# A decoder layer on one core: weight halves staged in places of their own, the output weights split inside the first batch, the second batch's input loaded behind the weights

## The chip, the core and the metric

The kernel runs on one core of one Trainium2 chip. The metric is device microseconds for one execution, lower is better. Five engines matter: TensorE (PE in the rows, its weight loads PEld), VectorE (DVE), ScalarE (ACT), GpSimd (POOL) and SyncE (SP), which here only issues DMAs. A `q` behind an engine's name (SPq) is its instruction queue: the row is the issue of a DMA. Each engine works through its own instructions in program order and waits on semaphores for the others.

## The reference, cut to what matters

The input x is 16 batches of 256 tokens with 512 features. Three blocks follow each other, each added to x: attention with 16 heads and a position penalty (ALiBi), a gated long convolution with ctx_2048 as key and value, and a mixture of 8 experts, two for each token.

```python
x = x + _L0_attn_ref(_layernorm(x), Wq, bq, Wk, bk, Wv, bv, Wo, bo, slopes)
x = x + _L0_xattn_ref(ctx_2048, ctx_2048, _layernorm(x), ssm_kernel, D, 8)
x = x + _L0_ffn_ref(_layernorm(x), router_gate, expert_gate_up, expert_down)

# inside the attention
q = (x @ Wq.T + bq) * scaling          # k and v alike
scores = q k' + slopes * -|i - j|
probs = softmax(scores)
return (probs v) @ Wo.T + bo
```

## The kernel before, in words

Only the start of the attention block is touched. Its matmuls must be nearly exact in float32, so each weight matrix (`wq`, `wk`, `wv`, `wo`) is split into a rounded part `hi` and a remainder `lo`. The 512 rows of a matrix come in two halves of 512 KB. A half is loaded by SP into a staging tile, ScalarE copies it into `hi` (`split_hi`, L920, a count on `w_hi_ready`), and VectorE subtracts `hi` from the staging tile into `lo` (`split_lo`, L754, a count on `w_ready`). Before the change there are two staging tiles, `w_in0` and `w_in1`, for eight halves, so the DMA of half n (L309, for `wo` four DMAs in L306) waits until half n-2 has been split.

The first batch is prepared ahead of the loop, the *prologue*. VectorE takes the statistics of the batch's x (`token_stats`, L600 and L605), GpSimd works out 1/sqrt(variance) in a chain of 14 tiny operations (`rstd_of`, L33 to L45), VectorE normalises (`normalise`, L609), TensorE transposes (L436), and the result is split into `xn_t_hi` (ScalarE, L811) and `xn_t_lo` (VectorE, L616). TensorE then projects: queries (L457, 48 matmuls), keys (L457, 48), values (L466, 24). Each projection is written to PSUM in two halves and taken out by ScalarE (`keep_q_hi` L829, `keep_k_hi` L843, `keep_v` L816) and then VectorE (`keep_q_lo` L626, `keep_k_lo` L635). The next projection may overwrite a half only when both are done (`q_kept`, `k_kept`). SP copies the four parts into `q_stack` and `k_stack` (L324), three DMAs for each of four groups of heads and each of the two; a group's scores wait for its six. SP's queue is written in one fixed order: the x loads, the weights, the table `row_table`, and then the stacks.

A *step* handles one batch in 16 slots, one for each head. In slot h TensorE does the scores of head h+2 (L519), a piece of a projection of the next batch, and the transposes of the probabilities of head h (L530). VectorE forms scores plus penalty and their maximum (`score_max`, L654) and the penalty itself (`head_alibi`, L643); ScalarE the exponentials (L853) and, for most heads, the copy of the transposed probabilities (L863). After four heads comes `pv` (L548). The same step prepares batch n+1 on TensorE, while statistics and normalisation are those of batch n+2. The first step therefore finds batch 1 already normalised: the prologue does statistics, inverse root and normalisation for batches 0 and 1. The output projection of batch 0, the first reader of `wo`, runs in the second step (slots 11 and 12).

GpSimd, after the two inverse roots, adds the output bias to x (`add_output_bias`, L389, writes `x_mid`), first in slot 1 of the first step. In the prologue every engine's order is that of the code.

## Time and profile before

| | us |
|---|---|
| median of 3 runs (1698.08 to 1701.9) | 1699.89 |
| profiled execution: time | 1701.08 |
| profiled execution: span, first to last instruction | 1699.4 |
| PE busy in the span | 1492.0 (88%) |
| DVE busy in the span | 1142.3 (67%) |
| ACT busy in the span | 672.0 (40%) |
| POOL busy in the span | 712.8 (42%) |

Times inside the program are microseconds from the span's start. An engine's busy share is an average over stages with different limits. In the page's picture of the span in 40 equal slices, PE is busy 5, 8 and then 9 tenths or more in the first three: the low share is in the first slice, which holds the prologue.

### The profile page before, as it was taken

The page shows a single profiled execution, that of the slowest core. Times are in us where ns is not written, and L with a number is a line of the kernel's source. Part 1 is how long each engine was busy: PE and PEld are TensorE (multiplying, and loading weights), DVE is VectorE, ACT ScalarE, POOL GpSimd, SP SyncE. Part 2 cuts the span into 40 slices and gives each one's busy share as a digit, 9 for nine tenths or more (in the row PEclk, how much of TensorE's full clock was granted, in tenths as well). Part 3 has the DMA queues.
Part 4 walks back from the last instruction along what each step waited for, and adds up shares of the span by engine and source line. Part 5 has one row for each costly group of instructions (what it writes and reads, how often), then busy time and mean ns, then how long its engine had stood idle before and what let it go on. Part 6 is the DMA issues. An engine that isn't in the chain of part 4 may idle for free. (4 is left out here: it accounts for less than half of the span.)

```text
span 1699.4 us, 34312 instructions
## 1 busy us (share of the span) xinstructions
PE 1492.0 (88%) x8665; PEld 1189.4 (70%) x8666; DVE 1142.3 (67%) x3594; ACT 672.0 (40%) x1818; POOL 712.8 (42%) x1162
## 2 busy tenths in 40 slices
PE   5899999999999999779897899876761999999997
PEld 4788888888888888566665666656760776677765
DVE  4777777777777777669999999997654223223232
ACT  3777777777767777610000100001331223332232
POOL 2011111111111110158887288861767355545553
PEclk9999999999999999999999899995555999999999
DMA  5544434343434343641113011104896455555552
GB/s 163 130 109 108 101 98 101 90 108 87 107 82 103 90 105 88 233 154 49 43 49 137 17 46 49 43 18 155 191 248 131 80 102 95 97 99 100 99 100 47
DMA packets 89774, 172.21 MB, mean 101 GB/s; under 512 B 26384, under 2 KB 26384, under 8 KB 88656
## 3 DMA queue, kind: packets, MB, share of 16 engines
q1 hardware_dynamic: 63584, 122.46, 27.3%
q0 software_dynamic: 18176, 35.80, 11.8%
q10 hardware_dynamic: 7920, 12.93, 3.0%
q8 instruction: 30, 0.49, 0.1%
q14 instruction: 64, 0.52, 0.1%
HBM read 78.10 MB, written 44.79 MB: 72 GB/s over the span
## 5 line engine op out<-in xcount | busy, mean ns | idle before, releaser
L1097 PE MATMUL ps_y<-pairs,taps 128*128 128x288 f32 x1280 | 324.5, 410 | 35.4 <-DVE prods L1170 32.1
L1097 PEld LDWEIGHTS ps_y<-pairs,taps 128*128 128x128 f32 x1280 | 238.6, 190 | 120.8 <-POOL pairs L1041 41.6
L853 ACT ACTIVATE probs<-neg_scores,neg_max 128x256 f32<-128x256 f32 x512 | 255.2, 505 | 25.9 <-DVE neg_max L654 25.9
L1170 DVE TENSOR_TENSOR prods<-ps_y,q_g 128x224 f32<-128x224 f32 (+7 forms) x960 | 251.4, 404 | 17.7 <-issue 8.0
L654 DVE CUSTOM_DVE_ANT_0 neg_scores<-ps_scores,alibi 128x256 f32<-128x256 f32 x512 | 194.9, 418 | 90.4 <-PE ps_scores L519 61.9
L1041 POOL TENSOR_TENSOR pairs<-ctx_g 128x32 f32 (+11 forms) x512 | 215.7, 459 | 42.4 <-PE ps_y L1097 32.0
L1533 POOL DMA_INDIRECT out<-y_row,back x72 | 113.2, 1572 | 174.9 <-DMA out<-y_row,back 140.6
L863 ACT ACTIVATE probs_t<-ps_probs_t 128x512 f32<-128x512 f32 x208 | 124.0, 596 | 130.4 <-PE ps_probs_t L530 130.4
L530 PE MATMUL ps_probs_t<-ident,probs 128*128 128x128 f32 x1024 | 159.3, 280 | 8.7 <-ACT probs L853 8.7
L403 POOL COPY inv_wide<-inv_sum 128x512 f32<-128x512 f32 x32 | 20.6, 672 | 318.7 <-DVE inv_sum L670 318.7
L1920 DVE TENSOR_TENSOR st_lo<-ps_x,st_hi 128x512 fp32r<-128x512 f32 x72 | 49.8, 692 | 145.8 <-ACT st_hi L1711 145.8
L530 PEld LDWEIGHTS ps_probs_t<-ident,probs 128*128 128x128 f32 x1024 | 124.4, 144 | 22.5 <-ACT probs L853 9.2
L1642 PE MATMUL ps_down<-w_down,hidden_t 128*128 x288 | 135.3, 592 | 0.6 <-DVE hidden_t L1910 0.6
L519 PE MATMUL ps_scores<-k_stack,q_stack 96*128 96x256 f32 x512 | 128.4, 334 | 6.2 <-DVE wo_lo L754 4.0
L1050 POOL TENSOR_TENSOR prods<-prods 128x512 f32<-128x512 f32 x64 | 98.6, 1541 | 65.1 <-DVE prods L1170 65.1
L1622 PE MATMUL ps_gu<-w_gu_hi,st_hi 128*128 x288 | 121.1, 420 | 0.2 <-DVE st_lo L1920 0.2
L1622 PE MATMUL ps_gu<-w_gu_hi,st_lo 128*128 x288 | 115.2, 400 | 0.0
L1622 PE MATMUL ps_gu<-w_gu_lo,st_hi 128*128 x288 | 114.3, 397 | 0.0
L643 DVE TENSOR_SCALAR alibi<-dist_neg,slope_scaled 128x384 f32<-128x384 f32 x256 | 111.4, 435 | 0.0
L1176 DVE TENSOR_REDUCE q_g<-prods 128x1536 f32 (+1 forms) x64 | 110.7, 1729 | 0.6 <-POOL prods L1050 0.6
L1697 ACT ACTIVATE xt_c<-ps_x 128x512 f32<-128x512 f32 x32 | 19.1, 597 | 231.8 <-DVE xn_c L1755 205.3
L1914 DVE TENSOR_TENSOR hidden<-ps_gu,silu_g 128x256 f32<-128x256 f32 x72 | 30.6, 425 | 114.2 <-ACT silu_g L1718 114.2
(190 smaller groups left out, 3232.6 us busy)
## 6 DMA issues: line engine op xcount, KB each, us to landing
q_stack<-q_hi SPq DMA_DIRECT2D x128, 128.0 KB, 2.3
k_stack<-k_hi SPq DMA_DIRECT2D x128, 128.0 KB, 2.3
taps<-kernel_pad SPq DMA_DIRECT2D x64, 256.0 KB, 3.1
x_in<-in_x SPq DMA_DIRECT2D x16, 512.0 KB, 3.6
q_stack<-q_lo SPq DMA_DIRECT2D x64, 128.0 KB, 2.3
k_stack<-k_lo SPq DMA_DIRECT2D x64, 128.0 KB, 2.3
x_rows<-x_mid SPq DMA_DIRECT2D x16, 512.0 KB, 3.0
ctx_g<-in_ctx_t SPq DMA_DIRECT2D x2, 4096.0 KB, 12.2
```

Of the source, the lines that this page charges most:

```text
L519: last = pe.matmul(ps_scores[h % 2][:, tt, :], q_stack[:, r, c, tt * P:tt * P + P], k_stack[:, r, c, :], start=True, stop=True)
L530: last = pe.transpose(ps_probs_t[h % 2][:, jt, tt * P:tt * P + P], probs[h % 2][:, tt, jt * P:jt * P + P], ident[:])
L643: dve.tensor_scalar(alibi[h % 2][:], dist_neg[:], slope_scaled[:, HEADS[h]:HEADS[h] + 1], None, ALU.mult).then_inc(alibi_ready, 1)
L654: last = dve.tensor_tensor_reduce(neg_scores[h % 2][:, tt, :], ps_scores[h % 2][:, tt, :], alibi[h % 2][:, P - P * tt:P - P * tt + T], -Q_ ...
L853: last = act.activation(probs[h % 2][:, tt, :], neg_scores[h % 2][:, tt, :], ACT.Exp, bias=neg_max[par][:, h, tt:tt + 1], scale=-1.0, accu ...
L863: act.activation(probs_t[h % (2 * HPC)][:], ps_probs_t[h % 2][:], ACT.Copy).then_inc(probs_t_kept[h % 2], 1)
L1041: last = pool.tensor_tensor(pairs[par][:, :, :, col:col + n], head_of(ctx_g, k * 2 + par, i, n), head_of(ctx_g, k * 2 + par, j, n), ALU.mult)
L1097: last = pe.matmul(ps_y[par][:, lc, 0:GB * PAIRS], taps[r][:, block_cols:block_cols + P], pairs[par][:, mc, :, :], start=(mc == 0), stop=( ...
L1170: last = dve.tensor_tensor(prods[par][:, :, :, to:to + n, term], y[:, :, :, col:col + n], head_of(q_g, own, q_from, n), ALU.mult)
L1533: pool.indirect_dma_start(out=out_rows, out_offset=bass.IndirectOffsetOnAxis(ap=back[r][:, 0:1], axis=0), in_=y_row[r % BUFS][:], in_offse ...
L1622: last = pe.matmul(ps_gu[:, r % 2, :], st[r % 2][x_part][:, c, :], w_gu[w_part][:, ds(e, 1), c, :].rearrange("p o f -> p (o f)"), start=(c ...
L1642: last = pe.matmul(ps_down[:, r % 2, :], hidden_t[r % 2][:, c, :], w_down[:, ds(e, 1), c, :].rearrange("p o f -> p (o f)"), start=(c == 0) ...
```

## The change

There are now eight load semaphores, one for each half, and eight staging places that are tiles not yet in use at that time: `w_in0`, `w_in1` for `wq`, `inv_wide` and `x_mid1` for `wk`, `w_in0`, `w_in1` again for `wv` (these two wait for the split of `wq`), `o_norm` and `inv_b` for `wo`. SP's queue has x of batch 1 behind the value weights. ScalarE's and VectorE's splits of `wo` move out of the prologue into slots 3 and 5, and 4 and 6, of the first step. On VectorE the statistics of batch 1 move from before the first split to behind that of `wv`, their normalisation to the end of the prologue, and the splits of `wk` behind the small constants. TensorE's wait for all eight splits moves from the first scores to the first output projection; GpSimd's first bias sum and ScalarE's first `inv_b` get waits that protect the staged weights.

```diff
-            w_load = [sem(f"w_in_load{i}") for i in range(WEIGHT_BUFS)]
+            w_load = [sem(f"w_in_load{i}") for i in range(8)]
...
+            staged = [w_in[0][:], w_in[1][:], inv_wide[:], x_mid[1][:], w_in[0][:], w_in[1][:],
+                      one_tile(o_norm), one_tile(inv_b)]
+            WO_HI_SLOTS, WO_LO_SLOTS = (3, 5), (4, 6)
...
                 load_x(0, 0)
-                load_x(0, 1)
...
-                        if n >= WEIGHT_BUFS:
-
-                            sp.wait_ge(w_ready, n + 1 - WEIGHT_BUFS)
...
+                    if src is wv_t:
+
+                        sp.wait_ge(w_ready, half + 1)
...
+                    if n == 5:
+                        load_x(0, 1)
...
-                    if not (isinstance(k, int) and k == 0):
+                    if isinstance(k, int) and k == 0:
+
+                        pool.wait_ge(w_ready, 4)
+                    else:
...
                 def output_rows(k, par, tt, piece, keys_after):
                     if piece == 0:
+                        if is_first(k, par):
+                            pe.wait_ge(w_ready, 8)
...
                     v_rows(0, 0, n // 2, n % 2, False)
-                pe.wait_ge(w_ready, 8)
                 scores(0, 0, 0)
...
+                        if not has_before and h in WO_LO_SLOTS:
+                            split_lo(6 + WO_LO_SLOTS.index(h))
...
-                for tt in range(TT):
-                    token_stats(0, 1, tt)
                 split_lo(0)
                 split_lo(1)
                 keep_t_lo(0, 0)
-                for tt in range(TT):
-                    normalise(0, 1, tt)
-                split_lo(2)
-                split_lo(3)
...
+                split_lo(2)
+                split_lo(3)
                 for half in range(2):
                     keep_q_lo(0, 0, half)
                 split_lo(4)
                 split_lo(5)
+                for tt in range(TT):
+                    token_stats(0, 1, tt)
                 for half in range(2):
                     keep_k_lo(0, 0, half)
-                split_lo(6)
-                split_lo(7)
+                for tt in range(TT):
+                    normalise(0, 1, tt)
...
+                        if is_first(k, par):
+                            act.wait_ge(w_ready, 8)
                         act.activation(inv_b[:, 2 * half:2 * half + 2, :], ps_proj[:, half, :], ACT.Copy)\
...
+                        if not has_before and h in WO_HI_SLOTS:
+                            split_hi(6 + WO_HI_SLOTS.index(h))
...
-                split_hi(6)
-                split_hi(7)
                 exponentials(0, 0, 0)
 
-                act.wait_ge(w_ready, 8)
+                act.wait_ge(w_ready, 6)
```

SP's queue at the start of the program, before the change. A row is one DMA or several alike: line, destination and source, size, and the semaphore it waits on.

```order
L287 DMA x_in<-in_x 128x2x512 x2
L309 DMA w_in<-in_wq_t 128x2x512 x2
L309 DMA w_in<-in_wk_t 128x2x512 [waits w_ready] x2
L309 DMA w_in<-in_wv_t 128x2x512 [waits w_ready] x2
L306 DMA w_in<-in_wo_t 32x2x512 [waits w_ready]
L306 DMA w_in<-in_wo_t 32x2x512 x3
L306 DMA w_in<-in_wo_t 32x2x512 [waits w_ready]
L306 DMA w_in<-in_wo_t 32x2x512 x3
L314 DMA row_table<-free_rows 128x1056 [waits free_row_step]
L324 DMA q_stack<-q_hi 32x1024 [waits q_kept]
```

The same queue after the change.

```order
L295 DMA x_in<-in_x 128x2x512
L315 DMA w_in<-in_wq_t 128x2x512 x2
L315 DMA inv_wide<-in_wk_t 128x2x512
L315 DMA x_mid<-in_wk_t 128x2x512
L315 DMA w_in<-in_wv_t 128x2x512 [waits w_ready] x2
L295 DMA x_in<-in_x 128x2x512
L312 DMA o_norm<-in_wo_t 32x2x512 x4
L312 DMA inv_b<-in_wo_t 32x2x512 x4
L319 DMA row_table<-free_rows 128x1056 [waits free_row_step]
L329 DMA q_stack<-q_hi 32x1024 [waits q_kept]
```

Of the eight halves' transfers only those of `wv` still wait, each for a split of `wq`; those of `wo` have no wait of their own.

VectorE in the prologue before the change, from the normalisation of batch 0 to the first penalties.

```order
L609 TENSOR_SCALAR xn<-x_in,moments,rstd 128x512 [waits rstd_ready] x2
L600 BN_STATS stats<-x_in 128x6 [waits x_load1] x2
L754 TENSOR_TENSOR wq_lo<-w_in,wq_hi 128x1024 [waits w_hi_ready] x2
L616 TENSOR_TENSOR xn_t_lo<-ps_proj,xn_t_hi 128x512 [waits xt_kept] x2
L609 TENSOR_SCALAR xn<-x_in,moments,rstd 128x512 [waits rstd_ready] x2
L754 TENSOR_TENSOR wk_lo<-w_in,wk_hi 128x1024 [waits w_hi_ready] x2
L769 CAST dist<-dist_i 128x384 [waits small_load,consts]
L626 SCALAR_TENSOR_TENSOR q_lo<-ps_proj,bq_col,q_hi 128x256 [waits q_kept] x4
L754 TENSOR_TENSOR wv_lo<-w_in,wv_hi 128x1024 [waits w_hi_ready] x2
L635 SCALAR_TENSOR_TENSOR k_lo<-ps_proj,bk_col,k_hi 128x256 [waits k_kept] x4
L754 TENSOR_TENSOR wo_lo<-w_in,wo_hi 128x1024 [waits w_hi_ready] x2
L643 TENSOR_SCALAR alibi<-dist_neg,slope_scaled 128x384 [waits alibi_step]
```

And after it, from the normalisation of batch 0 as well.

```order
L618 TENSOR_SCALAR xn<-x_in,moments,rstd 128x512 [waits rstd_ready] x2
L720 TENSOR_TENSOR wq_lo<-w_in,wq_hi 128x1024 [waits w_hi_ready] x2
L625 TENSOR_TENSOR xn_t_lo<-ps_proj,xn_t_hi 128x512 [waits xt_kept] x2
L772 CAST dist<-dist_i 128x384 [waits small_load,consts]
L720 TENSOR_TENSOR wk_lo<-inv_wide,wk_hi 128x1024 [waits w_hi_ready]
L720 TENSOR_TENSOR wk_lo<-x_mid,wk_hi 128x1024 [waits w_hi_ready]
L635 SCALAR_TENSOR_TENSOR q_lo<-ps_proj,bq_col,q_hi 128x256 [waits q_kept] x4
L720 TENSOR_TENSOR wv_lo<-w_in,wv_hi 128x1024 [waits w_hi_ready] x2
L609 BN_STATS stats<-x_in 128x6 [waits x_load1] x2
L644 SCALAR_TENSOR_TENSOR k_lo<-ps_proj,bk_col,k_hi 128x256 [waits k_kept] x4
L618 TENSOR_SCALAR xn<-x_in,moments,rstd 128x512 [waits rstd_ready] x2
L652 TENSOR_SCALAR alibi<-dist_neg,slope_scaled 128x384 [waits alibi_step]
```

The statistics of batch 1 (rows on `x_load1`) now stand between the splits of `wv` and the remainders of the keys; the normalisation, which waits for GpSimd's inverse root of these statistics, is the last large piece before the penalties.

VectorE in slots 4 to 6 of the first step after the change; the rows without `wo_lo` are those of before.

```order
L652 TENSOR_SCALAR alibi<-dist_neg,slope_scaled 128x384 [waits max_ready]
L720 TENSOR_TENSOR wo_lo<-o_norm,wo_hi 128x1024 [waits w_hi_ready]
L663 ISA neg_scores,neg_max<-ps_scores,alibi 128x256 [waits scores_ready,probs_ready,alibi_ready]
L663 ISA neg_max 128x1
L663 ISA neg_scores,neg_max<-ps_scores,alibi 128x256
L663 ISA neg_max 128x1
L652 TENSOR_SCALAR alibi<-dist_neg,slope_scaled 128x384 [waits max_ready]
L635 SCALAR_TENSOR_TENSOR q_lo<-ps_proj,bq_col,q_hi 128x256 [waits q_kept] x2
```

Each `wo_lo` stands behind a penalty and ahead of the next score work of its engine.

## Rows read from the trace of the kernel before

**Rows 1.** Windows: length, each engine's busy us (x), clock, DMA share, GB/s.

```profile
28.93:36.26 7.33, 7.33 (x48) 7.33 (x49) 4.33 (x6) 3.63 (x6) 0.00 (x0) 0.77 0.48 148
36.26:45.92 9.66, 5.63 (x27) 4.33 (x25) 3.39 (x5) 3.92 (x6) 0.00 (x0) 1.00 0.99 250
45.92:51.18 5.26, 4.67 (x20) 4.38 (x21) 4.21 (x17) 2.78 (x10) 0.00 (x0) 0.52 0.90 211
51.18:86.00 34.82, 32.06 (x259) 27.87 (x259) 24.32 (x92) 26.37 (x84) 2.96 (x14) 0.98 0.46 111
```

**Rows 2.** Timeline (start us, us, work): first statistics, POOL's inverse root.

```profile
4.36 1.29 DVE L600 BATCH_NORM_STATS2 stats<-x_in 128x6 f32<-128x512 f32 x2 [4.36 <-DMA x_in<-in_x]
...
6.25 0.23 POOL L33 TENSOR_SCALAR var_eps<-moments 128x2 f32<-128x2 f32 x1 [2.60 <-DVE moments L605]
...
11.44 1.00 DVE L609 TENSOR_SCALAR xn<-x_in,moments,rstd 128x512 f32<-128x512 f32 x2 [5.40 <-POOL rstd L45]
```

**Rows 3.** Timeline of VectorE and the first projection.

```profile
12.35 1.28 DVE L600 BATCH_NORM_STATS2 stats<-x_in 128x6 f32<-128x512 f32 x2
...
13.94 2.33 DVE L754 TENSOR_TENSOR wq_lo<-w_in,wq_hi 128x1024 fp32r<-128x1024 f32 x2
...
16.19 0.68 DVE L616 TENSOR_TENSOR xn_t_lo<-ps_proj,xn_t_hi 128x512 fp32r<-128x512 f32 x1
...
18.44 0.55 PE L457 MATMUL ps_proj<-xn_t_hi,wq_hi 128*128 128x256 f32 x1 [3.91 <-DVE xn_t_lo L616]
```

**Rows 4.** Timeline: the query projection and ScalarE's first copies.

```profile
22.20 0.28 PE L457 MATMUL ps_proj<-xn_t_hi,wq_lo 128*128 128x256 f32 x1
...
23.30 0.84 ACT L829 ACTIVATE q_hi<-ps_proj,bq_col 128x256 fp32r<-128x256 f32 x2 [1.71 <-PE ps_proj L457]
```

**Rows 5.** Timeline: POOL's second root and bias sum beside VectorE.

```profile
14.22 0.99 POOL L33 TENSOR_SCALAR var_eps<-moments 128x2 f32<-128x2 f32 x1 [2.82 <-DVE moments L605]
...
21.21 2.72 POOL L389 TENSOR_TENSOR x_mid<-x_in,bo_row 128x512 f32<-128x512 f32 x2
21.28 2.93 DVE L609 TENSOR_SCALAR xn<-x_in,moments,rstd 128x512 f32<-128x512 f32 x2 [2.99 <-POOL rstd L45]
...
24.13 1.21 DVE L754 TENSOR_TENSOR wk_lo<-w_in,wk_hi 128x1024 fp32r<-128x1024 f32 x1
```

**Rows 6.** Timeline: from the query to the key projection.

```profile
27.80 0.98 DVE L626 SCALAR_TENSOR_TENSOR q_lo<-ps_proj,bq_col,q_hi 128x256 fp32r<-128x256 f32 x2
28.88 0.84 ACT L829 ACTIVATE q_hi<-ps_proj,bq_col 128x256 fp32r<-128x256 f32 x2 [4.74 <-DVE q_lo L626]
...
28.93 0.46 PE L457 MATMUL ps_proj<-xn_t_hi,wk_hi 128*128 128x256 f32 x1 [2.85 <-DVE q_lo L626]
...
29.75 1.00 DVE L626 SCALAR_TENSOR_TENSOR q_lo<-ps_proj,bq_col,q_hi 128x256 fp32r<-128x256 f32 x2 [0.97 <-ACT q_hi L829]
```

**Rows 7.** Timeline: output weights' split to the first maximum.

```profile
42.42 1.99 ACT L920 ACTIVATE wo_hi<-w_in 128x1024 fp32r<-128x1024 f32 x2
...
43.50 2.36 DVE L754 TENSOR_TENSOR wo_lo<-w_in,wo_hi 128x1024 fp32r<-128x1024 f32 x2 [5.16 <-ACT wo_hi L920]
...
45.92 1.09 PE L519 MATMUL ps_scores<-k_stack,q_stack 96*128 96x256 f32 x4 [4.03 <-DVE wo_lo L754]
...
46.77 0.42 DVE L654 CUSTOM_DVE_ANT_0 neg_scores<-ps_scores,alibi 128x256 f32<-128x256 f32 x1 [0.24 <-PE ps_scores L519]
```

**Rows 8.** SP's last DMA of the first key stack; landing times.

```profile
42.34 0.60 SPq L324 DMA_DIRECT2D k_stack<-k_lo  x1
...
DMA to landing us min/median/max: 2.3/2.7/3.2
```

**Rows 9.** TensorE's waits, 48 to 90 us; two timeline rows.

```profile
PE ps_probs_t L530 <- ACT probs L853: 1.4, 2, 1.0
...
55.87 0.60 ACT L863 ACTIVATE probs_t<-ps_probs_t 128x512 f32<-128x512 f32 x1 [0.42 <-PE ps_probs_t L530]
...
57.87 1.07 PE L548 MATMUL ps_o<-probs_t,v 128*32 128x256 f32 x16
```

More of the change, by code:

```diff
@@ L265, in is_first, with one_tile @@
                 return isinstance(k, int) and k == 0 and par == 0 and h < 2
+            def one_tile(quarters):
+                return quarters[:].rearrange("p r t -> p (r t)").rearrange("p (c f) -> p c f", f=E)
+            halves = [(w, half) for w in (wq, wk, wv, wo) for half in range(2)]
+            staged = [w_in[0][:], w_in[1][:], inv_wide[:], x_mid[1][:], w_in[0][:], w_in[1][:],
+                      one_tile(o_norm), one_tile(inv_b)]
+            WO_HI_SLOTS, WO_LO_SLOTS = (3, 5), (4, 6)
             def steps(eng, emit):
@@ L383, in add_output_bias @@
                     wait_apart(pool, x_load[par], k * 16 + 16, passed)
[L384 removed]
+                    if isinstance(k, int) and k == 0:
+                        pool.wait_ge(w_ready, 4)
+                    else:
                         wait_apart(pool, x1_stored[par], k * 16, passed)
@@ L705, in x1_statistics, with split_lo @@
                     dve.tensor_copy(all_moments[:, ds(b * TT, TT), :], x1_moments_of[:]).then_inc(x1_moments, 1)
+                def split_lo(n):
+                    w, half = halves[n]
+                    dve.wait_ge(w_hi_ready, n + 1)
+                    dve.tensor_tensor(w[1][:, 2 * half:2 * half + 2, :], staged[n],
+                                      w[0][:, 2 * half:2 * half + 2, :], ALU.subtract).then_inc(w_ready, 1)
                 def step(k, par, has_before, has_after, has_after_next):
@@ L747, in _ @@
                     normalise(0, 0, tt)
-                halves = [(w, half) for w in (wq, wk, wv, wo) for half in range(2)]
-                def split_lo(n):
-                    w, half = halves[n]
-                    dve.wait_ge(w_hi_ready, n + 1)
-                    dve.tensor_tensor(w[1][:, 2 * half:2 * half + 2, :], w_in[n % WEIGHT_BUFS][:],
-                                      w[0][:, 2 * half:2 * half + 2, :], ALU.subtract).then_inc(w_ready, 1)
-                for tt in range(TT):
-                    token_stats(0, 1, tt)
                 split_lo(0)
@@ L913, in _ @@
                 act.dma_start(kernel_row[:, P:], ssm_kernel).then_inc(small_load, 16)
-                halves = [(w, half) for w in (wq, wk, wv, wo) for half in range(2)]
-                def split_hi(n):
-                    w, half = halves[n]
-                    act.wait_ge(w_load[n % WEIGHT_BUFS], n // WEIGHT_BUFS * 16 + (EC * 16 if w is wo else 16))
-                    act.activation(w[0][:, 2 * half:2 * half + 2, :], w_in[n % WEIGHT_BUFS][:], ACT.Copy)\
-                        .then_inc(w_hi_ready, 1)
                 split_hi(0)
```

25 lines of the change are left out of this document (12 added, 13 removed).

## The prediction

> **What bounds the kernel now.** I read the page first, then the prologue by stages, then its timeline engine by engine. The change lies in the first 51 us and the first step. From there on TensorE sets the pace: in the first step it is busy 32.06 of 34.82 us, ScalarE 26.37 and VectorE 24.32 [rows 1], and its waits for ScalarE's exponentials sum to 1.4 us [rows 9]. Whatever the prologue loses or saves should therefore arrive at the end one to one, if the first step stays as long as it is.
>
> In the prologue TensorE waits for others. The reader is to see four things. The first projection starts at 18.44, 2.25 us after VectorE's first `xn_t_lo` at 16.19, which stood behind the statistics of batch 1 and the split of `wq` [rows 3]. The keys start at 28.93 after 2.85 us idle, because the queries' remainders ran only at 27.80, behind a slow normalisation of batch 1, the split of `wk` and the constants [rows 5, 6]. The first scores start at 45.92 after 4.03 us idle, released by the last `wo_lo` [rows 7]. And the transfers of the stacks go through a DMA system that is 0.99 busy from 36.26 to 45.92 [rows 1], when the output weights, the table and both stacks come at once.
>
> **The change part by part.** I follow the chain through the new order, with durations from the rows.
>
> Start. The first batch's chain (statistics, POOL's root, normalised at 11.44 to 12.4 [rows 2]) is as before. VectorE then had 1.59 us of batch 1's statistics (12.35 to 13.94 [rows 3]) ahead of the split; they go. The projection starts at 18.44 - 1.59 = 16.85. The `wq` halves land earlier too, which nobody needs.
>
> Queries. They last from 18.44 to 28.93 - 2.85 = 26.08, so 7.64 us: to 22.20 the matmuls follow each other at 0.22 us (half clock), then 31 of them at (26.08 - 22.20)/31, about 0.125 [rows 4, 6]. They end at 24.5. ScalarE's first `q_hi` comes 4.86 us after the start (23.30 - 18.44), at 21.7; the remainders 0.87 later (29.75 - 28.88), to 23.6 [rows 4, 6]. VectorE is there in time: `xn_t_lo` ends about 16.6, the constants take 1.4 (27.80 less the end of the split, 24.13 + 2 x 1.21, rounded up), and `wk`, loaded at once and no longer behind the split of `wq`, is split by 18.0 + 2.4 = 20.4 [rows 5]. So nothing holds the keys at 24.5, and the 2.85 us idle go.
>
> Keys. At full clock 48 matmuls take about 5.9 us against 7.33 now, when the clock had fallen to 0.77 of full in the mean after the idle time [rows 1]. They end near 30.3. ScalarE: `q_hi` 24.6 to 25.5, `wv_hi` twice to 27.5 (1.99 for two [rows 7]), first `k_hi` 27.5 to 28.4. VectorE: `q_lo` to 26.5, `wv_lo` from 26.6 to 29.0 (2.36 for two), then the statistics of batch 1, 1.59, to 30.6. Only then the first `k_lo`, to 31.6: this is the price of the move, 2.3 us behind the 28.3 at which ScalarE was ready. Queued behind it are ScalarE's second `k_hi` (31.7), the second `k_lo` (32.6 to 33.6) and TensorE's values, which start at 31.7. They take 5.63 [rows 1] and end at 37.3. This bound is 4.6 us earlier than before, when they ended at 45.92 - 4.03 = 41.9 [rows 7].
>
> Stacks. SP needs about 0.6 us for each DMA [rows 8]: the 12 behind the split of `wq` (at 14.7) are issued by about 22, the query stacks of two groups (from 26.6) by about 30. It issues the first key stack at 33.7. Its third DMA ends 1.8 us later (42.94 at the latest row; each takes 0.60 [rows 8]) and lands 2.3 to 3.2 us after that. I take the median 2.7, so 38.2. That is the bound of the first scores: 7.7 us earlier.
>
> Batch 1's normalisation. This is what comes late next. GpSimd's root starts 1.89 us after the statistics did (6.25 - 4.36) and takes 5.19 (11.44 - 6.25) [rows 2]: from 29.0 to 36.1. Beside VectorE's `wq_lo` the same chain took 21.21 - 14.22 = 7.0 [rows 5], the upper bound. I take 5.2, since beside it now run `k_lo` and idle time. The normalisation then runs with GpSimd's bias sum, as it did at 21.28: 2.93 us instead of 1.00 alone [rows 2, 5], to 39.0. The two penalties take about 0.7 (45.86 to 46.77 less 0.24), and the first maximum starts at 39.9. Before it was 46.77 [rows 7]. Both other bounds lie ahead of it (scores from 38.2 are out by 39), so the difference is 46.77 - 39.9 = **6.9 us**.
>
> SBUF — State Buffer, § Who interferes with whom, in the Trainium skill, says that a VectorE instruction holds up GpSimd's reads when it has two inputs in SBUF, and does not with one. By it the chain beside `k_lo`, which reads PSUM and one SBUF tile, takes the 5.2; were it wrong here, 7.0 and a gain of 5.1.
>
> First step. ScalarE gets 1.99 and VectorE 2.36 us more in slots 3 to 6. ScalarE has 8.5 and VectorE 10.5 us free in the step [rows 1]. The tightest place I see is the first `pv`: ScalarE's copy runs at 55.87 and `pv` starts at 57.87 [rows 9]; a copy pushed by half a split (1.0 us, of which 0.42 was idle time before it) ends at 57.1. I cost it at 0. Without cover it would cost at most 1.99 + 2.36 = 4.4. The new waits of POOL (`w_ready` 4 at 20.4, POOL comes at 36), of TensorE and of ScalarE (8 splits, tens of us early) cost nothing.
>
> Clock. Before the keys the clock fell after 2.85 us idle, and it was 0.52 from 45.92 to 51.18 after 4.03 us [rows 1, 6, 7]. New idle times are about 1.4 us ahead of the values and some 1.6 us between the second scores and the third. At half clock the values would take up to 7.3 instead of 5.6 and the scores begin at 39.0, still within the maximum's 39.9. But the slow stretch at the start of the queries, 3.76 us now, may be longer when they start earlier: with 5.3 us, the stretch from 45.92 to 51.18, 0.8 us more, and the whole chain with it. I take 0.5 of this off: a gain of **6.4 us**. TensorE: Matmul & The Clock Gate, § What's actually happening, in the Trainium skill, reports that the number of slow matmuls at a kernel's start differs from run to run; one profile here can't show that.
>
> Sum: span 1699.4 - 6.4 = 1693.0. The profiled execution took 1701.08, so 1.7 lies around its span, and it stands 1.2 above the median of the runs. On the median: 1699.89 - 6.4 = 1693.5. A difference under 0.2% (3.4 us) can't be told from none.
>
> **The rivals.**
> 1. *The splits of `wo` are not hidden.* For it: they stand in program order ahead of exponentials and maxima that TensorE waits for, and it already waited twice there. Against: both engines have some 9 us free. Price 4.4, gain 2.0, time 1697.9.
> 2. *Clock or GpSimd.* The root takes 7.0, or the slow clock reaches into the next projection (half of 3.8 us more): each takes 1.8 or so. Gain 4.6 to 5.1, with both 3 to 3.5. Time 1695 to 1696.5.
> 3. *The change removes a wait that wasn't the last.* The first key stack before had landed at 42.94 + 2.7 = 45.6, only 0.3 ahead of the release by `wo_lo`. If the stack's transfers kept their time, because SP's queue stayed full, the gain would be 0.3: 1699.6. Against: the queue ahead of them is empty from 31 on and `k_kept` comes 4.7 us earlier.
> 4. *Slower.* Batch 1's x now lies behind seven transfers, and VectorE, in order, stands at its statistics with the keys' remainders, values and scores behind it. It is issued at about 15.3 and wanted at 29.0. A landing later than that costs one for one: beyond 35.4 the gain is gone, beyond 38.8 it is slower by over 0.2%, 1703.3. Against: x of batch 0 was there by 4.36, and a landing so late would need nearly 20 us in the queue, where the worst row here has 3.2 [rows 2, 8].
> 5. *More gain.* If the normalisation is not slowed, the stack's 38.2 binds: gain up to 8, 1691.9.
>
> **How the numbers follow.** Likeliest, gain 5.2 to 8: 0.70 (own range 1691.9 to 1694.7), rival 5 within it. Rival 2: 0.13. Rival 1: 0.10. Rival 3: 0.04. Rival 4: 0.03. Faster by over 0.2% takes the first and nearly all of rival 2 and a bit of rival 1 (partly hidden): 0.84. Same: 0.13. Slower: 0.03. The range leaves out the ends of the last three and some of the spread of medians, 3.8 us over three runs: 1690.5 to 1697.5.
>
> **What would show it.** Right: the first projection near 16.9 (VectorE going from `xn` straight to `wq_lo`), keys following the queries without idle time and at full clock, the first `k_lo` near 30.6 behind `bn_stats`, the first maximum near 39.9 released by the penalty, not by the scores; TensorE's waits in the first step no longer than before; every later stage earlier by the same 6 to 7 us. Wrong: TensorE idle before `pv` or the transposes in slots 4 to 7; a long first wait of `stats` on `x_in`; a slow clock through the values and into the next queries.

## The result, and the profile after

| | before | after |
|---|---|---|
| median of 6 runs, us | 1699.34 (1696.95 to 1701.9) | 1691.4 (1691.0 to 1693.35) |
| profiled execution, us | 1701.08 | 1691.31 |
| its span, us | 1699.4 | 1689.6 |

The ratio is 0.9956 with the interval 0.9943 to 0.9969, which is 7.5 us less (5.3 to 9.7). The change is faster by more than 0.2%; 1693.5 was predicted.

The page after shows the same work and nearly the same busy times: TensorE 1491.3 us, VectorE 1140.6, ScalarE 672.0. The gain is idle time that went. I read the prologue first, in the windows that answer to [rows 1]. Columns as there: length, busy us (count) of TensorE's matmuls, its weight loads, VectorE, ScalarE and GpSimd, the granted clock, the DMA share, GB/s.

```profile
16.95:25.32 8.37, 8.37 (x48) 8.37 (x49) 4.41 (x9) 1.86 (x4) 0.00 (x0) 1.00 1.04 254
25.32:32.34 7.02, 5.93 (x51) 5.75 (x49) 5.57 (x10) 3.64 (x7) 0.47 (x3) 1.00 0.57 155
32.34:38.00 5.66, 5.66 (x25) 4.40 (x25) 1.88 (x3) 1.38 (x3) 3.25 (x13) 1.00 0.56 129
38.00:46.84 8.84, 3.68 (x27) 3.07 (x26) 7.61 (x25) 5.26 (x17) 1.69 (x2) 0.99 0.91 207
46.84:50.09 3.25, 3.25 (x16) 3.25 (x16) 3.07 (x13) 3.25 (x10) 0.00 (x0) 0.51 0.62 190
50.09:80.29 30.20, 29.17 (x245) 25.50 (x244) 22.54 (x78) 23.78 (x74) 2.97 (x14) 1.00 0.37 83
```

The rows are, in order, the queries, the keys, the values, the first scores up to a wait of the first step, a stretch at half clock, and the rest of that step. The clock column is a mean over samples. In the first window it reads 1.00 although the queries begin slowly: the timeline has the matmuls about 0.22 us apart up to 22.63 and about half of that behind it.

Next TensorE's timeline at the places that answer to [rows 3, 6, 7].

```profile
16.95 0.55 PE L465 MATMUL ps_proj<-xn_t_hi,wq_hi 128*128 128x256 f32 x1 [2.35 <-DVE xn_t_lo L625]
...
25.32 0.28 PE L465 MATMUL ps_proj<-xn_t_hi,wk_hi 128*128 128x256 f32 x1
...
32.34 0.47 PE L474 MATMUL ps_proj<-wv_hi,xn_t_hi 128*128 128x512 f32 x1 [1.09 <-DVE k_lo L644]
...
38.00 0.74 PE L529 MATMUL ps_scores<-k_stack,q_stack 96*128 96x256 f32 x4
```

The keys follow the queries with nothing in brackets, so with no idle time; before, 2.85 us stood there. And VectorE's and GpSimd's, from the first `k_lo` to the first maximum:

```profile
31.22 0.97 DVE L644 SCALAR_TENSOR_TENSOR k_lo<-ps_proj,bk_col,k_hi 128x256 fp32r<-128x256 f32 x2
31.50 0.22 POOL L33 TENSOR_SCALAR var_eps<-moments 128x2 f32<-128x2 f32 x1 [20.02 <-DVE moments L614]
...
35.70 0.20 POOL L39 TENSOR_TENSOR newton<-var_eps,rstd 128x2 f32<-128x2 f32 x1 [0.56 <-POOL rstd L45]
...
37.00 2.69 POOL L397 TENSOR_TENSOR x_mid<-x_in,bo_row 128x512 f32<-128x512 f32 x2
37.08 2.89 DVE L618 TENSOR_SCALAR xn<-x_in,moments,rstd 128x512 f32<-128x512 f32 x2 [2.92 <-POOL rstd L45]
39.90 0.74 DVE L652 TENSOR_SCALAR alibi<-dist_neg,slope_scaled 128x384 f32<-128x384 f32 x2
40.56 0.41 DVE L663 CUSTOM_DVE_ANT_0 neg_scores<-ps_scores,alibi 128x256 f32<-128x256 f32 x1
```

The last thing the first maximum waits for is batch 1's normalisation: TensorE began the scores at 38.00, the maximum comes 2.56 us later, behind normalisation and penalties.

How far each point of the program has moved against the kernel before, in the profiled executions, is read from the starts of the same instructions in both timelines:

| point | before | after | difference |
|---|---|---|---|
| first maximum | 46.77 | 40.56 | -6.2 |
| first `pv` | 57.87 | 53.09 | -4.8 |
| end of the first step (reciprocal of `row_sum`) | 86.63 | 80.29 | -6.3 |
| a reciprocal in the middle of the attention | 341.28 | 335.04 | -6.2 |
| first `xn_c`, start of the routing stage | 1159.57 | 1153.26 | -6.3 |
| first `st_lo` behind that stage | 1314.41 | 1304.59 | -9.8 |

From there the 9.8 us stay to the end. In this pair of executions the change is worth 6.3 us, all won by the first maximum, and another 3.5 came in the routing stage, where no instruction was changed. Against the second execution of the kernel before (`e0`, below) it is 6.4 us at the first maximum, 5.5 at the first step's end and 6.0 at the routing stage.

### The profile page after: what moved, and what is told of

The parts are those of the page before. It is cut to its first block and busy times, and to the rows that moved or that the text cites. A ratio compares the mean times of both kernels' runs of the same rounds, so it can differ in the third digit from the quotient of the medians.

```text
span 1689.6 us, 34313 instructions
## 1 busy us (share of the span) xinstructions
PE 1491.3 (88%) x8665; PEld 1188.0 (70%) x8666; DVE 1140.6 (68%) x3594; ACT 672.0 (40%) x1818; POOL 710.5 (42%) x1162
## 3 DMA queue, kind: packets, MB, share of 16 engines
q1 hardware_dynamic: 63584, 122.46, 27.2%
## 5 line engine op out<-in xcount | busy, mean ns | idle before, releaser
L1920 DVE TENSOR_TENSOR hidden<-ps_gu,silu_g 128x256 f32<-128x256 f32 x72 | 30.6, 425 | 114.3 <-ACT silu_g L1724 114.3
```

## The experiments

Ten kernels. `e8` starts from the kernel before, the others from the one after. The table gives the starts in the profiled execution; "queries" is the length of that projection. Medians and ratios are against the kernel before on the same chip, whose medians were 1698.75 (`e1` to `e3`), 1697.29 (`e4` to `e7`) and 1698.73 (`e8` to `e10`). `e0` has one run. Each expectation explains the letters of its theories.

| | projection | queries | keys | scores | first maximum | first `pv` | first step's end | median us | ratio |
|---|---|---|---|---|---|---|---|---|---|
| before | 18.44 | 7.64 | 28.93 | 45.92 | 46.77 | 57.87 | 86.63 | 1699.34 | |
| after | 16.95 | 8.37 | 25.32 | 38.00 | 40.56 | 53.09 | 80.29 | 1691.4 | 0.9956 |
| e0 | 18.60 | | 29.11 | 45.93 | 46.92 | 58.03 | 85.75 | 1697.05 | |
| e1 | 18.58 | 7.4 | 27.17 | 38.71 | 39.40 | 52.02 | 79.42 | 1692.83 | 0.9956 [0.9939, 0.9973] |
| e2 | 16.98 | 8.0 | 25.00 | 37.65 | 42.48 | 55.33 | 82.53 | 1695.31 | 0.9966 [0.9950, 0.9983] |
| e3 | 16.79 | 7.34 | 24.13 | 38.55 | 39.34 | 50.44 | 77.74 | 1691.75 | 0.9957 [0.9941, 0.9973] |
| e4 | 16.93 | 7.5 | 24.47 | 37.13 | 37.83 | 50.74 | 79.07 | 1690.25 | 0.9960 [0.9946, 0.9974] |
| e5 | 17.02 | 7.6 | 24.61 | 36.08 | 36.77 | 47.87 | 76.28 | 1689.34 | 0.9950 [0.9935, 0.9966] |
| e6 | 16.88 | 8.3 | 25.14 | 36.61 | 37.31 | 51.16 | 78.75 | 1691.32 | 0.9960 [0.9947, 0.9974] |
| e7 | 16.83 | 5.82 | 22.65 | 35.31 | 37.88 | 50.50 | 77.59 | 1687.63 | 0.9939 [0.9921, 0.9956] |
| e8 | 18.46 | | 28.97 | 42.17 | 42.86 | 55.50 | 83.94 | 1695.41 | 0.9985 [0.9969, 1.0001] |
| e9 | 17.02 | 6.1 | 23.15 | 34.69 | 35.39 | 46.50 | 73.69 | 1687.53 | 0.9935 [0.9915, 0.9954] |
| e10 | 17.01 | 6.1 | 23.15 | 34.68 | 35.38 | 46.50 | 73.69 | 1686.27 | 0.9924 [0.9904, 0.9944] |

The intervals of the ratios are 4 to 7 us wide, so single microseconds are read from the starts, not from the medians.

### e0_before: the kernel before, once more

No edit. It asks whether the 3.5 us of the routing stage belong to the change.

> The kernel before, unchanged, profiled a second time. In the first pair of profiles the changed kernel is 6.2 us ahead at the first maximum, 6.3 ahead at the start of every later step and of the routing stage, and then 9.8 ahead behind the routing stage. Theory A (the routing stage, bound by DMAs, takes a few us more or less from run to run): the prologue's landmarks repeat within 0.3 us (first maximum 46.8, second step's reciprocal 86.6), and the length from the first xn_rows work at 1159.6 to the first st_lo at 1314.4 (154.8 us) differs from the first profile by over 1 us. Rival B (the change itself shortens the routing stage): it is 154.8 again within 0.5.

One row of windows for each execution, first `xn_c` to first `st_lo`: before, after, and this one.

```profile
1159.57:1314.41 154.84, 84.44 (x432) 81.36 (x433) 90.70 (x305) 37.11 (x57) 94.57 (x104) 0.50 0.83 196
```
```profile
1153.26:1304.59 151.33, 84.69 (x432) 81.45 (x433) 90.25 (x305) 36.91 (x57) 92.62 (x104) 0.50 0.82 201
```
```profile
1159.27:1310.11 150.84, 84.38 (x431) 81.30 (x432) 90.20 (x306) 37.12 (x57) 95.24 (x104) 0.50 0.83 201
```

The same code as before took 4.0 us less, with equal busy times and the DMA share at 0.83. Over all 13 profiled executions of this study the stage took 150.84 to 156.13 us (kernel after 151.33, `e5` 156.13), without order by kernel. The 3.5 us are within the spread between executions, and nothing ties them to the change. The stretch ahead of it, from the first step's end to the first `xn_c`, varies too, by less: 1072.1 to 1075.3 us. The first step's end came at 85.75 instead of 86.63, more than was expected: the kernel before waited 1.3 us there for a DMA (`k_stack<-k_lo`), this execution 0.3.

### e1_x1_first: batch 1 stays at its old place

```diff
                 load_x(0, 0)
+                load_x(0, 1)
...
-                    if n == 5:
-                        load_x(0, 1)
...
+                for tt in range(TT):
+                    token_stats(0, 1, tt)
                 split_lo(0)
                 split_lo(1)
                 keep_t_lo(0, 0)
+                for tt in range(TT):
+                    normalise(0, 1, tt)
...
-                for tt in range(TT):
-                    token_stats(0, 1, tt)
...
-                for tt in range(TT):
-                    normalise(0, 1, tt)
```

> The changed kernel with batch 1 put back: x of batch 1 is loaded second again, its statistics stand before the split of the query weights and its normalisation behind the first transposed copies. Theory A (the normalisation beside GpSimd's bias sum is what sets the first maximum at 40.56 in the changed kernel, and the move of batch 1 only exchanged one delay for another): the first projection starts at 18.4 instead of 16.95, the keys follow after about 1 us idle at 27.1, and the first maximum comes at 39.8, within 1 us of the changed kernel; second step's reciprocal near 80, time 1690 to 1693. Rival B (loading batch 1 behind the weights and starting 1.6 us earlier is worth its 1.6 us or more): first maximum at 42.2 or later, time 1693 or more.

Its timelines of VectorE, GpSimd and TensorE:

```profile
21.45 1.00 DVE L617 TENSOR_SCALAR xn<-x_in,moments,rstd 128x512 f32<-128x512 f32 x2 [3.02 <-POOL rstd L45]
...
26.04 0.98 DVE L634 SCALAR_TENSOR_TENSOR q_lo<-ps_proj,bq_col,q_hi 128x256 fp32r<-128x256 f32 x2
...
39.40 0.42 DVE L662 CUSTOM_DVE_ANT_0 neg_scores<-ps_scores,alibi 128x256 f32<-128x256 f32 x1 [3.67 <-PE ps_scores L528]
...
26.19 2.53 POOL L396 TENSOR_TENSOR x_mid<-x_in,bo_row 128x512 f32<-128x512 f32 x2 [4.78 <-DVE wk_lo L719]
...
27.17 0.36 PE L464 MATMUL ps_proj<-xn_t_hi,wk_hi 128*128 128x256 f32 x1 [1.20 <-DVE q_lo L634]
```

The projection starts 1.63 us later than after the change and the keys 1.85, but the first maximum comes 1.16 earlier, released by the scores. With batch 1 at its old place the normalisation takes 1.00 us, since GpSimd's bias sum, which has to wait for the split of `wk`, starts 4.7 us behind it. That is what brings the keys forward here. In the kernel before the same normalisation began at 21.28 and took 2.93 us, and VectorE then worked without a wait up to `q_lo` at 27.80 [rows 5, 6]; here it begins at 21.45, takes 1.93 us less, and `q_lo` comes at 26.04, 1.76 earlier, which is 1.93 less the later start. The own places for `wk` have no part in it. The keys then start after 1.20 us idle instead of 2.85 and take 5.83 us, at full clock, instead of 7.33. Moving batch 1 wins at the front and gives it back ahead of the first maximum: on top of the other edits no gain of it can be seen.

### e2_wo_in_prologue: the output weights' splits back in the prologue

```diff
-                        if not has_before and h in WO_LO_SLOTS:
-                            split_lo(6 + WO_LO_SLOTS.index(h))
...
                     normalise(0, 1, tt)
+                split_lo(6)
+                split_lo(7)
...
-                        if not has_before and h in WO_HI_SLOTS:
-                            split_hi(6 + WO_HI_SLOTS.index(h))
...
+                split_hi(6)
+                split_hi(7)
                 exponentials(0, 0, 0)
-                act.wait_ge(w_ready, 6)
+                act.wait_ge(w_ready, 8)
```

> The changed kernel with the four instructions that split the output weights back at the end of the prologue (ScalarE ahead of the first exponential, VectorE behind the normalisation of batch 1). Theory A (the split was on the path and is hidden in the first step): the first maximum moves from 40.56 to about 43.0 (2.36 us of VectorE), and the second step's reciprocal from 80.3 to about 82.6; time 1693 to 1695. Rival B (something else binds, or the first step pays for the split where it now stands): the reciprocal stays within 0.5 us of 80.3.

```profile
39.56 1.21 DVE L720 TENSOR_TENSOR wo_lo<-o_norm,wo_hi 128x1024 fp32r<-128x1024 f32 x1
40.69 1.21 DVE L720 TENSOR_TENSOR wo_lo<-inv_b,wo_hi 128x1024 fp32r<-128x1024 f32 x1
...
42.48 0.41 DVE L663 CUSTOM_DVE_ANT_0 neg_scores<-ps_scores,alibi 128x256 f32<-128x256 f32 x1
```

The two splits stand between the normalisation and the penalties and cost nearly their full length: the first maximum comes 1.9 us later than at 40.56 though the keys had started 0.3 earlier, and the scores, under way from 37.65, have to wait for it. From `pv` to the step's end it takes 27.2 us, as with the splits in the step.

### e3_two_places: `wk` staged in the two buffers of `wq`

```diff
-            staged = [w_in[0][:], w_in[1][:], inv_wide[:], x_mid[1][:], w_in[0][:], w_in[1][:],
+            staged = [w_in[0][:], w_in[1][:], w_in[0][:], w_in[1][:], w_in[0][:], w_in[1][:],
...
-                    if src is wv_t:
+                    if src is wk_t or src is wv_t:
-                        sp.wait_ge(w_ready, half + 1)
+                        sp.wait_ge(w_ready, n - 1)
```

> The changed kernel with the key weights staged in w_in0 and w_in1 again, so that their loads wait for the splits of the query weights, and those of the value weights for the splits of the key weights; everything else as changed. Theory A (places of their own for the weight halves are worth nothing here, the gain comes from the order of VectorE's work): the split of the key weights ends at about 21.4 instead of 20.4, ahead of the 23.4 at which the first query remainder can start, and the first maximum is within 0.4 us of 40.56. Rival B (the early loads are what lets the keys follow the queries): the keys start after idle time again and the first maximum is 2 us or more later; time above 1693.

VectorE's timeline, and the window of the queries:

```profile
20.38 1.23 DVE L720 TENSOR_TENSOR wk_lo<-w_in,wk_hi 128x1024 fp32r<-128x1024 f32 x1 [1.21 <-ACT wk_hi L892]
...
22.38 1.01 DVE L635 SCALAR_TENSOR_TENSOR q_lo<-ps_proj,bq_col,q_hi 128x256 fp32r<-128x256 f32 x2 [0.78 <-ACT q_hi L836]
```
```profile
16.79:24.13 7.34, 7.34 (x48) 7.34 (x49) 4.51 (x9) 2.95 (x4) 0.00 (x0) 1.00 0.60 196
```

And TensorE's first scores:

```profile
38.55 0.74 PE L529 MATMUL ps_scores<-k_stack,q_stack 96*128 96x256 f32 x4 [1.71 <-DMA k_stack<-k_lo]
```

`wk` is split by 21.61, 2.5 us before the keys start. So the own places for `wk` win nothing at the keys. They do at the stack. Everything behind `wk` in SP's queue is later here, and though the third DMA of the key stack was issued at 34.2, 1.2 us ahead of the kernel after, TensorE waits 1.71 us for the stack; that the later transfers hold it up is argued, not tested. The slow normalisation just hides it: the maximum comes at 39.34 behind the penalties and not behind the scores. The first maximum was expected within 0.4 of 40.56 and came at 39.34, because the queries took 7.34 us instead of 8.37: the slow stretch at their start was shorter in this execution.

### e4_bias_late: GpSimd's bias sum behind the first maximum

```diff
                         pool.wait_ge(w_ready, 4)
+                        pool.wait_ge(max_ready, 1)
```

> The changed kernel with one more wait: GpSimd's first bias sum starts only after the first maximum, so that it no longer runs beside VectorE's normalisation of batch 1. Theory A (the first maximum is bound by the normalisation, slowed to 2.89 us by the bias sum): the normalisation takes about 1.0, the first maximum comes at 38.8, then bound by the scores at 38.0. Rival B (the slow normalisation is not the bias sum's doing): it still takes 2.9 and the maximum stays at 40.6. Time 1689 to 1692.

```profile
36.23 1.00 DVE L619 TENSOR_SCALAR xn<-x_in,moments,rstd 128x512 f32<-128x512 f32 x2 [2.92 <-POOL rstd L45]
```

The same pair of normalisations takes 1.00 us instead of 2.89 when the bias sum is not beside it. Of the 2.73 us that the first maximum gained (38.8 was expected, 37.83 came), 0.85 are from keys that started earlier, which leaves 1.9. The first `pv` keeps 2.35 and the step's end 1.22, since TensorE waited there 1.0 us for the DMA of a key stack. At the routing stage 0.9 us are left (1152.36 against 1153.26), and the medians' ratio, 0.9960, shows no gain over the change's 0.9956.

### e5_early_stats and e6_early_stats_bias: batch 1's statistics ahead of the queries' remainders

```diff
-                    if n == 5:
+                    if n == 3:
                         load_x(0, 1)
...
                 split_lo(3)
+                for tt in range(TT):
+                    token_stats(0, 1, tt)
...
                 split_lo(5)
-                for tt in range(TT):
-                    token_stats(0, 1, tt)
```

`e6` adds `pool.wait_ge(w_ready, 6)` in the place of 4, so that the bias sum also keeps clear of the split of `wv`.

> The changed kernel with batch 1's x loaded behind the key weights and its statistics placed where VectorE waited 2.9 us for the first query copy. GpSimd's root is then done by about 27.5 and its bias sum runs beside the split of the value weights. Theory A (the statistics' 1.6 us and the root's 5.3 leave the path): the first key remainder starts at 29.7 instead of 31.2, the first maximum at 37.9 if the two engines don't hold each other up and at 39.6 if the bias sum stretches the value split by its 2.5 us. Rival B (those pieces are hidden already and the stack transfers bind): 40.6 as before.

> As e5, and GpSimd's first bias sum waits for the split of the value weights too. Theory A: value split 2.4 us, first key remainder at 29.7, values behind the keys without idle time at 31.1, first scores at 37.2, first maximum at 37.9, 2.7 us ahead of the changed kernel, and the second step's reciprocal near 77.6. Time 1687 to 1690. Rival B (what is gained before the first step is lost in it, because ScalarE and TensorE's clock hold the first heads): the reciprocal stays within 0.7 us of 80.3.

`e5`, timelines of VectorE and GpSimd:

```profile
20.46 1.26 DVE L609 BATCH_NORM_STATS2 stats<-x_in 128x6 f32<-128x512 f32 x2
...
28.91 1.00 DVE L644 SCALAR_TENSOR_TENSOR k_lo<-ps_proj,bk_col,k_hi 128x256 fp32r<-128x256 f32 x2
...
26.89 1.03 POOL L41 TENSOR_TENSOR newton<-newton,rstd 128x2 f32<-128x2 f32 x1 [0.18 <-POOL newton L39]
```

Loaded two places earlier in SP's queue, the x of batch 1 is there by 20.46, the statistics fill idle time, and the first `k_lo` runs at 28.91 instead of 31.22. The first maximum gains 3.8 us, 1.1 more than the best case expected: here the root and normalisation no longer end the prologue. GpSimd's steps beside the split of `wv` stretch to 1.03 us, but the split itself took 2.36 us for two halves, no more than before, so `e6` had nothing to win; its first maximum is 0.5 later, which is the 0.5 by which its keys started later. What does differ is the clock. 40 to 48 us of `e5` and of `e6`:

```profile
40.00:48.00 8.00, 5.54 (x50) 5.17 (x52) 6.92 (x23) 7.18 (x23) 0.00 (x0) 1.00 0.80 209
```
```profile
40.00:48.00 8.00, 5.48 (x29) 5.08 (x28) 6.90 (x22) 6.12 (x19) 0.00 (x0) 0.68 0.90 224
```

`e5` does 50 matmuls in the time in which `e6` does 29. The edit of `e6` is hardly the reason, since the bias sum started at 29.61 instead of 29.38; the cause is not shown. From the first maximum to the first `pv` it is 11.10 us with the clock up and 13.85 with it down.

### e7_warm_clock: matmuls in TensorE's idle time ahead of the queries

```diff
+                def warm(count):
+                    for i in range(count):
+                        pe.matmul(ps_o[:, 0, 0:P], ident[:], ident[:], start=True, stop=True)
+
+                pe.wait_ge(moments_ready, 2)
+                warm(14)
                 x_transposes(0, 0)
+                warm(8)
```

The products of these 22 matmuls are used by nothing.

> The changed kernel with 22 extra matmuls of the identity with itself into an unused bank: 14 after batch 0's statistics, 8 behind the first transposes, where TensorE is idle. Their results are not used. Theory A (the slow clock at the start of the queries, 5.7 us of it in the changed kernel, is what the forecast lacked, and costs 2.5 us there): the query projection takes 5.8 instead of 8.4 us, the keys start at 22.9 instead of 25.3, and the first maximum comes at about 38.2. Rival B (the length of the slow stretch is of no consequence, since VectorE's splits hold the keys anyway): keys earlier, first maximum within 0.5 us of 40.56.

```profile
16.83:22.65 5.82, 5.82 (x48) 5.82 (x49) 4.42 (x9) 1.87 (x4) 0.00 (x0) 1.00 1.03 296
```

The queries take 5.82 us, as long as the keys do at full clock (5.93), instead of 8.37. The first maximum is 2.7 us earlier. The slow stretch at the start of the queries costs about 2.5 us in the kernel after, and 22 matmuls in idle time took it away. The 0.5 us of the prediction were meant only for its growth against the kernel before.

### e8_wo_only: the kernel before with only the output weights changed

```diff
+            staged = [w_in[0][:], w_in[1][:], w_in[0][:], w_in[1][:], w_in[0][:], w_in[1][:],
+                      one_tile(o_norm), one_tile(inv_b)]
+            WO_HI_SLOTS, WO_LO_SLOTS = (3, 5), (4, 6)
...
-                pe.wait_ge(w_ready, 8)
                 scores(0, 0, 0)
...
+                        if not has_before and h in WO_LO_SLOTS:
+                            split_lo(6 + WO_LO_SLOTS.index(h))
...
-                split_lo(6)
-                split_lo(7)
```

ScalarE's splits and the waits for all eight splits move in the same way as in the change. GpSimd's bias sum has no new wait here.

> The kernel before with one part of the change alone: the output weights have staging places of their own and are split in the first step; the order of batch 1, the key splits and the loads of the key and value weights are those of before. Theory A (the wait for wo_lo was the last only by a little, behind it stands the first key stack, whose DMAs now queue behind the early output weights no longer): keys still at 28.9, values from 36.3 to 41.9, first key stack issued from 38.5, first scores at about 43, first maximum at 43.8, so 3.0 us of the 6.2; time near 1696. Rival B (the stack keeps its old landing of 45.6): maximum at 46.4, 0.4 us gained. Rival C (this part is the whole gain): maximum at 40.6.

SP's queue and VectorE:

```profile
38.47 1.14 SPq L328 DMA_DIRECT2D k_stack<-k_hi  x2
39.65 0.60 SPq L328 DMA_DIRECT2D k_stack<-k_lo  x1
...
42.86 0.42 DVE L659 CUSTOM_DVE_ANT_0 neg_scores<-ps_scores,alibi 128x256 f32<-128x256 f32 x1 [3.83 <-PE ps_scores L525]
```

The first maximum comes 3.9 us earlier, 63% of the 6.2, and it is the scores that release it; 43.8 was expected. The third DMA of the key stack ends at 40.25, where before it ended at 42.94 [rows 8]: the stack's transfers, too, had stood behind the output weights. The medians alone would not show this gain: the interval of the ratio, 0.9969 to 1.0001, takes in 1.

### e9_early_warm and e10_warm_step: together

`e9` is `e5` and `e7` in one. `e10` adds 10 of the same unused matmuls ahead of the transposes of slot 2 in the first step.

> e5 and e7 together: early statistics and the 22 idle matmuls before the queries. Theory A (the two gains add in the prologue, since one shortens the queries and the other the chain behind them): keys at 22.7, first scores at about 34.3, first maximum at 35.0, 5.5 us ahead of the changed kernel; time 1684 to 1688. Rival B (VectorE's statistics, now 20.5 to 22.1, hold up the first query remainder, ready at 20.9): first maximum at 36 or later.

> e9 and 10 more idle matmuls (2.4 us at full clock) in the gap of 2.5 us in which TensorE waits for the third head's exponentials, in the first step only. Theory A (that gap lets the clock fall, and with it the first heads and query matmuls run slow): no stretch of granted clock 0.5 between 36 and 50, and from the first maximum to the second step's reciprocal 38.5 us, as in the best of the runs so far (38.4), instead of the 39.7 of the changed kernel. Rival B (the gap is harmless, or the filler delays the transposes): 39.5 or more.

TensorE's waits for ScalarE's exponentials up to 80 us (83 for the kernel after), of `e9`, of `e10`, and of the kernel after (total us, times, longest):

```profile
PE ps_probs_t L540 <- ACT probs L868: 3.5, 2, 2.5
```
```profile
PE ps_probs_t L540 <- ACT probs L871: 1.3, 2, 1.0
```
```profile
PE ps_probs_t L540 <- ACT probs L860: 3.5, 2, 2.5
```

Both reach the first maximum at 35.4 and the step's end at 73.69, 6.6 us ahead of the kernel after, and in both the way to the first `pv` takes 11.1 us. `e9` waited 2.5 us in one piece, as the kernel after did, and its clock stayed at 1.00. So what the fillers of the step are worth can't be read here; they cost nothing. `e10` has the lowest median of all, 1686.27 (1682.68 to 1687.93), 0.9924 of the kernel before [0.9904, 0.9944]. Its interval does not clear that of `e9`, and in the profiled executions `e9` is 1.9 us ahead at the routing stage (1147.13 against 1149.00).

## Why the prediction was right, point by point

**The start.** 16.85 was predicted, 16.95 measured; nearly the whole of the 1.59 us of the removed statistics arrived.

**The queries.** The step that was mis-sized. I carried over 7.64 us and took 0.5 off the gain for a longer slow stretch. They took 8.37: slow for 5.7 us instead of 3.76, a little beyond the 5.3 that I took as the bound. Over the executions of kernels with the same matmuls ahead of them they took 7.3 to 8.4, and 5.8 when TensorE had been kept at work (`e7`). The true price here was 0.7 us against that sum, of a size that changes with the execution.

**The keys.** No idle time ahead of them and 5.93 us long, against 5.9. The sum gave two reasons, and the runs bear out one. The early load of `wk` wasn't needed: in the kernel before VectorE went from the normalisation of batch 1 straight into the split of `wk` [rows 5], and in `e3` the keys follow the queries though `wk` waits for the places of `wq`. What held the keys was the normalisation of batch 1, by its place and by its length. `e3` moves it away. `e1` leaves it and has it 1.93 us shorter, by the bias sum's new wait for the split of `wk`, which the change has for the sake of the staged weights and which the prediction priced at nothing; it brings the keys to within 1.20 us of the queries. `e8`, with neither, keeps 2.88 us idle. At the first maximum `e8` stands at 42.86, `e1` at 39.40, `e3` at 39.34 and the kernel after at 40.56 (1.0 of the 1.2 us between the last two is the length of their queries). The bias sum's wait alone, on top of the kernel before, was not run.

**`k_lo`, values, stack.** 31.22, 32.34 and 38.00 against 30.6, 31.7 and 38.2. The first two are late by 0.6, as the keys were by 0.8. The stack was issued at 34.25 instead of 33.7. Its third DMA was issued at 35.43 and ended on SP's queue at 36.02, and the scores, whose weight load waited 0.4 us for it, started at 38.00. The rows' time to landing counts from the start of an issue: 2.2 to 2.7 us in this stretch, where 38.00 less 36.02 is 1.98. The prediction added it to the end of the issue, 0.6 too much, and the later issue cancelled that.

**Batch 1's normalisation.** The step that decided, and it held. The root took 5.58 us against 5.2, the pair of normalisations 2.89 beside the bias sum against 2.93, and the first maximum was released by it, at 40.56 against 39.9. (The terms as written, 36.1 and 2.93 and 0.7, come to 39.7; the 39.9 holds a slip of 0.2.) 5.58 is near the 5.2 and far from the 7.0 of the other case. The 0.38 more are one gap, the 0.56 at 35.70, which stands before the same operation of `e3` too (34.49). By the rule of the Trainium skill (SBUF — State Buffer, § Who interferes with whom) the root beside `k_lo` was to be undisturbed, and the trace agrees: the steps beside it took 0.19 to 0.22 us. The page limits the case of one SBUF input to instructions outside the 2-port perf modes, which the prediction left out. The normalisation has one SBUF tensor as input as well, and it did not run undisturbed beside the bias sum. `e4` shows the bias sum to be what stretches the normalisation: 1.00 without it.

**The output weights.** Their splits in the first step cost 0, as predicted: `e5`, `e9` and `e10` have them there and need 11.1 us from the first maximum to the first `pv`, as the kernel before did without them, and behind `pv` the kernel after and `e2` both need 27.20. `e2` shows it from the other side, 2.2 us where they were. Rival 1 falls. `e8` gives their share: 3.9 of the 6.2 us. Rival 3 falls as well: it took the stack's landing at 45.6 for fixed (from the start of the issue, 42.34 and 3.2, it is 45.5 at the latest), but in `e8` the stack was issued 2.6 us earlier and the scores began at 42.17.

**The first step.** The sum is right and its parts are not. I named "TensorE's waits in the first step no longer than before" as a sign, and it is false. The wait for ScalarE's exponentials in this row of TensorE's timeline was not there before:

```profile
46.84 1.12 PE L540 MATMUL ps_probs_t<-ident,probs 128*128 128x128 f32 x4 [2.47 <-ACT probs L860]
```

Behind it the clock was 0.51 up to 50.09, and the way from the first maximum to the first `pv` grew from 11.10 to 12.53 us. From `pv` to the step's end it shrank from 28.76 to 27.20, where the kernel before had waited 1.3 us for a key stack. So 1.4 was lost and 1.6 won, neither foreseen, and the step's 39.9 became 39.7. That the parts cancel is luck.

The wait itself costs nothing. From the first maximum to these transposes it takes 6.29 us in the kernel before, 6.28 after and 6.30 in `e9`, with TensorE's clock at 0.51, 0.98 and 1.00 there: the length is not TensorE's, which at full clock is only done sooner and waits for longer (0.40 us before, 2.47 after). The cost is the clock behind it: from the transposes to `pv` 4.81 us before and in `e9`, at 1.00, and 6.25 after, at 0.74. `e2` spends 6.29 us at 0.50 and then 6.56 at 0.70, which makes its 12.85. The windows, two of before and two of after:

```profile
46.77:53.06 6.29, 5.31 (x24) 4.77 (x22) 5.08 (x21) 4.66 (x16) 0.00 (x0) 0.51 0.90 210
53.06:57.87 4.81, 4.81 (x40) 4.64 (x40) 4.07 (x17) 4.30 (x15) 0.00 (x0) 1.00 0.53 158
40.56:46.84 6.28, 2.94 (x22) 2.54 (x22) 5.05 (x22) 4.67 (x16) 0.00 (x0) 0.98 0.91 207
46.84:53.09 6.25, 6.25 (x41) 6.08 (x41) 5.30 (x18) 5.25 (x16) 0.00 (x0) 0.74 0.32 99
```

**The end.** 6.3 us arrive at the routing stage one to one, against 6.4. So exact an agreement is in part luck: that stretch varies by 3.2 us between executions, and `e10`, 6.6 us ahead of the kernel after at the first step's end, is 4.3 ahead at the routing stage. The rest of the profiled difference and of the medians' 7.5 to 7.9 is within the spread of that stage, 5.3 us between executions. My range had room for it, since it counted the spread of medians; the routing stage as its source I had not seen. Rival 4 did not come about, VectorE went from the split of `wv` to batch 1's statistics at 29.63 without a wait. Rival 5's other bound, the stack at 38.2, was about right. In `e4` the two bounds meet: the scores start at 37.13, the penalties at 37.15, and the maximum comes at 37.83.

**What stays open.** Why the clock falls behind a wait of about 2.5 us in some executions (the kernel after, `e1`, `e4`, `e6`, `e7`, `e8`) and not in others (`e5`, `e9`); it costs 1.4 to 1.8 us, 2.75 in `e6`. And how much of the 5.2 us between the kernel after and `e9` at the first maximum is repeated in each execution: the medians' difference is 3.9 with ranges that nearly touch.

## What to carry to other kernels

When a change has several parts, ask of each what it does alone, down to the waits that are there for safety only. Here the staging places for `wk` freed nothing at the keys; a wait that was to protect a staged weight took the bias sum away from the normalisation and won 1.9 us in `e1`; and moving batch 1 put the two beside each other again, ahead of the first maximum, where the normalisation took nearly three times as long. Follow a moved step down to the engine that runs beside it in its new place. And where a stage limited by DMA follows, its spread between executions can be nearly as large as the gain: read the gain from the starts ahead of it, in more than one execution.

## What the runs showed of the hardware

- At the start of the queries, behind a TensorE with little to do, matmuls ran at the lower clock level (1.2 GHz; 0.22 us apart) for 3.8 us before and 5.7 us after; with 22 matmuls in the idle time ahead of it there was no slow stretch (5.82 us for 48, 0.12 us each).
- The same wait of 2.5 us was followed by a clock of 0.51 for 3.25 us in the kernel after and by 1.00 in `e9`.
- VectorE's pair of normalisations took 2.89 us beside GpSimd's bias sum (2.69, kernel after) and 1.00 without it (`e4`); beside the queries' remainders the bias sum took 2.53 (`e1`). With a split of weights on VectorE it was GpSimd that was stretched (0.20 to 1.03 us for a step, `e5`), and VectorE's split was not (2.36 for two).
- GpSimd's inverse root of 128x2 numbers took 5.2 to 5.6 us, 0.20 for a step and 0.18 between steps, and 7.0 beside VectorE's split of `wq` (kernel before, [rows 5]).
- With the clock at 0.51 or at 0.98, the way from the first maximum to the third head's transposes took 6.29 and 6.28 us: there TensorE's clock changed its wait and not the time.
- A stage with a DMA share of 0.81 to 0.83 took 150.84 to 156.13 us in 13 executions, with TensorE busy for 84.35 to 84.69 us in each.
